# Graph network layers on eight cores: work moved off POOL, tables loaded in another order, zero products left out

### Which function is being tuned?

```python
def reference(x, adj, nodemask, ...):            # x (64, 128, 64), adj (64, 128, 128) of 0 and 1
    x = _layernorm(x + _L0(x, adj))   # mean, max, min, std over neighbours, three scalings, W_post
    x = _layernorm(x + _L1(x, adj))   # adj @ (x @ weight) + bias
    x = _layernorm(x + _L2(x, adj, nodemask))  # dilated adjacency; weighted quantiles, two-layer MLP
    x = _layernorm(x + _L3(x, adj))   # (adj + I) @ x / rowsum(adj + I)
    return x

# _L2: neighbours are ranked, some removed, and for every node and channel the neighbours'
# values are sorted; quantiles 0.25, 0.5, 0.75 are interpolated and summed with weights:
    sv = jnp.sort(vals, axis=2)
    for tau, wt in zip(TAUS, QWEIGHTS):
        agg = agg + wt * (gather(lo) * (1.0 - frac) + gather(hi) * frac)
    out = x + agg
    h = jax.nn.relu(out @ W1 + b1)
    y = h @ W2 + b2
```

### Which lines change?

POOL no longer clears the unused rows of `rowsel`, `emp`, `sgnT` and `table` (the tables come padded to 128 rows by DMA, `table` with 640 KB instead of 160), no longer builds `adjD`, centres the weights, copies `Pb` or weighs ranks 0 and 4. VectorE centres the weights and weighs all ranks. ScalarE copies `Pb`, scales it to `PD`, spreads the graph columns and fills `wmm` and `bdw`; `adjD`'s diagonal part comes from TensorE. The column of partition indices comes from a second iota on POOL. ScalarE's dummy Ln stands first in its list, ahead of its DMA issues, and a dummy Sqrt stands behind `lg`. SyncE reads the flag before it waits for the stores. Steps `wu` and `kw` are left out of `TENSOR_ORDER`, and all lists are in a new order.

```diff
 TENSOR_ORDER = """
-    wu:0@0 wu:1@0 wu:2@0 wu:3@0 wu:4@0 wu:5@0 wu:6@0 kc@0 rk@0 dg@0 dg@1 lv@0 qp@0 kc@1 rk@1 so1@0 nr@0 q1@0 qp@1 q2@0
...
-    ck@0 x2s@0 wr:1@1 kw:2@1 b1@1 b2x@1 kw:1@1 b2@1 wr:2@1 ds@0 ds@1 g2:0@1 g2:1@1 hx@0 hr:0@0 b3@1 kw:2@0 hr:4@0
-    hr:6@0 hr:8@0 hr:1@0 hr:5@0 hr:2@0 hr:3@0 hr:7@0 kw:5@0 c4@0 hx@1 kw:10@1 hr:0@1 x2s:0@1 kw:2@0 c6@0 hr:4@1 hr:6@1
-    hr:8@1 hr:1@1 hr:5@1 hr:2@1 hr:3@1 hr:7@1 x2s:1@1 c4:0@1 c4:1@1 kw:4@1 c6:0@1 kw:1@1 c6:1@1"""
+    dg@0 kc@0 rk@0 lv@0 dg@1 kc@1 rk@1 qp@0 nr@0 lv@1 so1@0 q1@0 so1@1 q2@0 nr@1 qp@1 ss@0 g0:0-0@0 g0:0-1@0 va@0
...
+    hx@0 hr:0@0 b3@1 ds@1 hr:4@0 hr:6@0 hr:8@0 hr:1@0 x2s@0 hr:5@0 hr:2@0 hr:3@0 x2s:0@1 hr:7@0 c4@0 hx@1 c6@0 hr:0@1
+    hr:4@1 hr:6@1 hr:8@1 hr:1@1 hr:5@1 hr:2@1 hr:3@1 hr:7@1 x2s:1@1 c4:0@1 c4:1@1 c6:0@1 c6:1@1"""
 SCALAR_ORDER = """
-    ld@0 rke@0 qo@0 k1@0 pm@0 rke@1 pl@0 ab@0 lg@0 ac@0 e0:0-0@0 asq@0 qo@1 e0:0-1@0 vt@0 rl@0 e0:1-0@0 k1@1 sd@0
...
-    c2e:1@0 dse@1 n2q@0 rt:2@0 n3q@0 rt:3@0 c2e:0@1 c2e:1@1 tb@0 n2q:0@1 rt:2-0@1 n2q:1@1 rt:2-1@1 n3q:0@1 rt:3-0@1
...
+    tb@0 ld@0 rg@0 rke@0 rke@1 qo@0 k1@0 pm@0 ab@0 pl@0 lg@0 ac@0 e0:0-0@0 asq@0 e0:0-1@0 vt@0 qo@1 e0:1-0@0 rl@0
...
 VECTOR_ORDER = """
...
-    so:6-12@1 so:12-18@1 so:18-24@1 so:24-30@1 so:30-36@1 so:36-42@1 so:42-48@1 wg:0@1 so:48-54@1 so:54-60@1 wg:4@1
-    nx:2@0 wg:6@1 so:60-66@1 wg:8@1 wg:1@1 wg:5@1 wg:2@1 wg:3@1 wg:7@1 nx:3@0 nx:2-0@1 nx:2-1@1 nx:3-0@1 nx:3-1@1"""
...
+    so:12-18@1 so:18-24@1 so:24-30@1 so:30-36@1 wg:7@0 so:36-42@1 so:42-48@1 so:48-54@1 wg:0@1 so:54-60@1 nx:2@0
+    wg:4@1 wg:6@1 so:60-66@1 wg:8@1 wg:1@1 wg:5@1 wg:2@1 wg:3@1 wg:7@1 nx:2-0@1 nx:2-1@1 nx:3@0 nx:3-0@1 nx:3-1@1"""
 GPSIMD_ORDER = """
-    cs@0 sk@0 ad@0 wc@0 pf@0 sk@1 odd@0 ad@1 pf@1 wgp:0@0 wgp:4@0 wgp:0@1 f3@0 wgp:4@1"""
+    cs@0 sk@0 odd@0 sk@1 f3@0"""
...
-                sp.dma_start(table[0:32, :, :, :].rearrange("p k a d -> p (k a d)"), tables).then_inc(table_in, 16)
+                sp.dma_start(table[:, :, :, :].rearrange("p k a d -> p (k a d)"), tables).then_inc(table_in, 16)
...
             def ds(t):
                 pe.wait_ge(s["Pf"], given(t))
-                pe.wait_ge(s["adjD"], given(t))
...
                 for g in range(G):
-                    last = new(cols(PQ[t.b], g), Pf[t.b][:, g, :], adjD[t.b][:, g, :])
+                    last = (add if g else new)(cols(PQ[t.b], g), Pf[t.b][:, g, :], adjT[t.b][:, g, :])
+                    last = add(cols(PQ[t.b], g), PD[t.b][:, g, :], ident)
...
+            def pf(t):
+                act.wait_ge(s["P"], given(t))
+                act.wait_ge(rows_ok, 1)
+                A(Pf[t.b][:, :, :], Pb[t.b][:, :, :], ACT.Copy)
+                for g in range(G):
+                    last = A(PD[t.b][:, g, :], Pb[t.b][:, g, :], ACT.Copy, scale=factor(t, g, DEN1))
+                last.then_inc(s["Pf"], 1)
...
             def tb(t):
                 act.wait_ge(made, 2)
-                A(unused[:, :], gt[0][:, 0, 0:1], ACT.Ln)
+                A(unused[:, 0:1], ones_row[:, 0:1], ACT.Ln)
             def lg(t):
                 act.wait_ge(den_ok, 1)
                 A(logden[:, :], den[:, :], ACT.Ln).then_inc(logs, 1)
+                A(unused[:, 1:2], unused[:, 0:1], ACT.Sqrt, bias=eps)
+            def rg(t):
+                act.wait_ge(consts_in, 16)
+                A(rowgraph[:, :, :], graph_at.unsqueeze(2).broadcast_to([128, G, 128]), ACT.Copy).then_inc(graphs_ok, 1)
+            def wx(t):
+                act.wait_ge(centred, 1)
+                act.wait_ge(made, 2)
+                A(wmm[:, :], flat(raw[:, 6:9, :]), ACT.Copy, scale=turned)
...
             def cs(t):
-                V.iota(place_f[:, :], [[1, 128]], base=0, channel_multiplier=0,
+                V.iota(place, [[1, 128]], base=0, channel_multiplier=0, allow_small_or_imprecise_dtypes=True)
+                V.iota(index_at[:, :], [[0, 1]], base=0, channel_multiplier=1,
                        allow_small_or_imprecise_dtypes=True).then_inc(index_ok, 1)
...
-                own(V.memset(rowsel[64:128, :], 0.0))
-                for b in range(TURNS):
-                    own(V.memset(emp[b][64:128, :], 0.0))
...
-                for at in (slice(32, 64), slice(64, 128)):
-                    own(V.memset(table[at, :, :, :], 0.0))
...
             def ws(t):
                 dve.wait_ge(w_rest_in, 16)
-                V.tensor_reduce(rawmean[:, :], raw, AX.X, ALU.add).then_inc(raw_sum, 1)
+                own(V.tensor_reduce(rawmean[:, :], raw, AX.X, ALU.add))
+                V.scalar_tensor_tensor(out=raw, in0=per_row(rawmean[:, :]), scalar=-1.0 / D, in1=raw, op0=ALU.mult,
+                                       op1=ALU.add).then_inc(centred, 1)
...
                 run(SYNC_ORDER, steps_of)
+                general_path(sp, steps_of, GENERAL["sync"])
                 sp.wait_ge(stored, 16 * TURNS)
-                general_path(sp, steps_of, GENERAL["sync"])
```

More of the change, by code:

```diff
@@ L68 @@
 MISC = THR + (K0 + 1) * G
[L69 to L72, removed]
+NOT_MEMBER, EPS_COL, STEP_COL, CAP_COL, ONE_COL, TURNED, LN_COL = range(MISC, MISC + 7)
+GRAPH_AT = MISC + 7
+CF = GRAPH_AT + G
 BIAS_ROWS = (0, 64, 96)
@@ L169 @@
 LAST_STEP = finished(STEPS, ENDS)
-DVE_RANKS = [r for r in sorted(range(RANKS), key=lambda r: LAST_STEP[r]) if r not in POOL_RANKS]
-LAST_RANK = DVE_RANKS[-1]
+RANK_ORDER = sorted(range(RANKS), key=lambda r: LAST_STEP[r])
+LAST_RANK = RANK_ORDER[-1]
 class Turn:
@@ new lines @@
+    g0:1-0@0 wp@0 q1@1 rk2@0 g0:1-1@0 g0:2-0@0 so2@0 g0:2-1@0 q2@1 mt@0 cr@0 g0:3-0@0 g0:3-1@0 yx@0 ptr@0 ss@1 ym:1@0
+    ymx:0@0 ym:0@0 wr:0@0 ymx:1@0 va@1 yb:0@0 yb:1@0 g0:0-0@1 rk2@1 yc:0@0 yc:1@0 g0:0-1@1 g0:1-0@1 mt@1 g0:1-1@1
+    so2@1 b1@0 g0:2-0@1 b2x@0 b2@0 g0:2-1@1 cr@1 g0:3-0@1 g0:3-1@1 yx@1 g2:0@0 ptr@1 g2:1@0 ymx:0@1 ym:0@1 ymx:1@1
+    yb:0@1 ym:1@1 yb:1@1 yc:0@1 wr:1@0 wr:2@0 yc:1@1 ck@0 b3@0 wr:0@1 wr:1@1 b1@1 b2x@1 b2@1 ds@0 wr:2@1 g2:0@1 g2:1@1
+    hx@0 hr:0@0 b3@1 ds@1 hr:4@0 hr:6@0 hr:8@0 hr:1@0 x2s@0 hr:5@0 hr:2@0 hr:3@0 x2s:0@1 hr:7@0 c4@0 hx@1 c6@0 hr:0@1
@@ new lines @@
+    hr:4@1 hr:6@1 hr:8@1 hr:1@1 hr:5@1 hr:2@1 hr:3@1 hr:7@1 x2s:1@1 c4:0@1 c4:1@1 c6:0@1 c6:1@1"""
+SCALAR_ORDER = """
+    tb@0 ld@0 rg@0 rke@0 rke@1 qo@0 k1@0 pm@0 ab@0 pl@0 lg@0 ac@0 e0:0-0@0 asq@0 e0:0-1@0 vt@0 qo@1 e0:1-0@0 rl@0
+    rk2e@0 e0:1-1@0 sd@0 pm@1 k2@0 e0:2-0@0 e0:2-1@0 wx@0 mts@0 bx@0 sg@0 e0:3-0@0 pl@1 e0:3-1@0 pte@0 ab@1 ac@1
+    yme:0@0 k1@1 asq@1 wv:0@0 yme:1@0 rl@1 vt@1 yse:0@0 yse:1@0 sd@1 e0:0-0@1 n0q@0 e0:0-1@1 rt:0@0 rk2e@1 e0:1-0@1
+    e0:1-1@1 b1e@0 k2@1 mts@1 e0:2-0@1 n1q@0 e0:2-1@1 rt:1@0 e0:3-0@1 sg@1 e0:3-1@1 e2:0@0 pte@1 e2:1@0 yme:0@1 pf@0
+    yme:1@1 yse:0@1 yse:1@1 wv:1@0 n0q@1 rt:0@1 wv:2@0 wv:0@1 b3e@0 b1e@1 n1q@1 rt:1@1 wv:1@1 wv:2@1 dse@0 e2:0@1
+    e2:1@1 pf@1 dse@1 b3e@1 c2e:0@0 c2e:1@0 n2q@0 rt:2@0 n3q@0 rt:3@0 c2e:0@1 c2e:1@1 n2q:0@1 rt:2-0@1 n2q:1@1
+    rt:2-1@1 n3q:0@1 rt:3-0@1 n3q:1@1 rt:3-1@1"""
@@ L204 @@
 SYNC_ORDER = "ld@0 st@0 st@1"
 VECTOR_ORDER = """
[L206 to L209, removed]
@@ new lines @@
+    h0:0-4@0 h0:4-8@0 ng@0 h0:8-13@0 dr@0 ws@0 f2@0 we@0 bi:1@0 tr:0-0-4@0 s2@0 h2:0-3@0 tr:0-4-7@0 tr:0-7-10@0 em@1
+    ng@1 tr:1-0-4@0 tr:1-4-7@0 tr:1-7-10@0 dr@1 we@1 h0:0-4@1 h2:3-7@0 h2:7-11@0 h0:4-8@1 h0:8-13@1 nx:0@0 tr:0-0-4@1
+    tr:0-4-7@1 s2@1 tr:0-7-10@1 h2:0-3@1 nx:1@0 r1@0 r2@0 tr:1-0-4@1 tr:1-4-7@1 h2:3-7@1 h2:7-11@1 tr:1-7-10@1
+    so:0-6@0 so:6-12@0 so:12-18@0 so:18-24@0 so:24-30@0 so:30-36@0 nx:0@1 so:36-42@0 ck@0 so:42-48@0 wg:0@0 so:48-54@0
+    nx:1@1 r1@1 r2@1 so:54-60@0 so:60-66@0 wg:4@0 wg:6@0 wg:8@0 wg:1@0 wg:5@0 wg:2@0 wg:3@0 so:0-6@1 so:6-12@1
@@ L241, in adj_kernel @@
         consts_at = sb("consts_at", [128, CF])
-        place_f = sb("place_f", [128, 128])
+        index_at = sb("index_at", [128, 1])
+        colsel = sb("colsel", [128, 2, 128], BF16)
+        unit = sb("unit", [128, D], BF16)
         ident = sb("ident", [128, 128])[:, :]
@@ L245, in adj_kernel @@
             "place", "identb", "negid", "umx", "after", "ahead"))
-        rowsel = sb("rowsel", [128, G * 128 + W0], BF16)
+        rowgraph = sb("rowgraph", [128, G, 128], BF16)
+        pcol = sb("pcol", [128, W0], BF16)
         table = sb("table", [128, K2 + RANKS, 2, D], BF16)
@@ L266, in adj_kernel @@
         logmax = sb("logmax", [128, 2, B])
-        filled = sb("filled", [SEL_ROWS, TURNS])
+        filled = sb("filled", [128, TURNS])
         all_zero = sb("all_zero", [128, 128], BF16)
-        unused = sb("unused", [128, 1])
+        unused = sb("unused", [128, 2])
         excess = sb("excess", [128, 4])
@@ L273, in adj_kernel @@
         thr = consts_at[:, THR:MISC].rearrange("p (k g) -> p k g", g=G)
-        not_member, eps, ones_f, index, ln_eps = (consts_at[:, k:k + 1] for k in (
-            NOT_MEMBER, EPS_COL, ONE_COL, INDEX, LN_COL))
-        step_at = consts_at[0:32, STEP_COL:STEP_COL + 1]
+        not_member, eps, ones_f, turned, ln_eps, step_at = (consts_at[:, k:k + 1] for k in (
```

(107 more changed lines are left out.)

21 lines of the change are left out of this document (2 added, 19 removed).

### What did one profiled run look like?

One profiled execution on the slowest core, in us unless ns is written; L12 is line 12 of the kernel. 1 busy time (PEld: TensorE's weight loads), 2 busy tenths in 40 slices (PEclk: granted clock), 3 DMA queues, 4 the chain that ended last, 5 costly groups with the idle time before them and its releaser, 6 DMA issues.

```text
span 104.9 us, 2082 instructions; the slowest of 8 cores (98.9 to 104.9 us)
## 1 busy us (share of the span) xinstructions
PE 81.6 (78%) x636; PEld 57.2 (55%) x636; DVE 74.1 (71%) x328; ACT 58.4 (56%) x195; POOL 32.4 (31%) x76
## 2 busy tenths in 40 slices
PE   5600599996959859989999998899999986993500
PEld 2100598743625548966764886584676535981400
DVE  1059737999947896714998798999999999600330
ACT  0040204899899849799966358384306401459730
POOL 5999660988867840000000000030200051000000
PEclk9999999999999999999999999999999999599855
DMA  0997000000000000000000000000000000010010
GB/s 16 192 278 185 17 0 0 3 6 0 3 0 3 0 0 0 6 0 0 0 0 3 6 0 0 0 0 6 0 3 0 3 0 6 0 50 0 0 49 20
DMA packets 1877, 2.25 MB, mean 21 GB/s; under 512 B 611, under 2 KB 1382, under 8 KB 1862
## 3 DMA queue, kind: packets, MB, share of 16 engines
q1 hardware_dynamic: 1424, 1.95, 7.2%
q10 hardware_dynamic: 438, 0.12, 0.6%
HBM read 1.80 MB, written 0.26 MB: 20 GB/s over the span
## 4 chain that ended last, share of the span: by engine, by line
DVE 41%; PE 28%; ACT 17%; DMA 5%; issue 5%; DVEq 0%; ACTq 0%
DVE slot L1618 8%; DVE hot L1618 8%; PE pna L499 6%; PE pna L496 6%; PE ring L496 5%; DMA consts_at<-consts_dram 5%; DVE drop L1474 4%; DVE hot L1486 3%; PE rest L496 3%; PE adj L499 2%; ACT sq L1088 2%; DVE ident L1367 2%; DVE ahead L1365 2%; PE adj L496 2%; PE ring L499 2%
## 5 line engine op out<-in xcount | busy, mean ns | idle before, releaser
L1273 POOL TENSOR_TENSOR slot<-slot,weigh 128x256 f32<-128x256 f32 x2 | 2.0, 989 | 37.9 <-DVEq L1625 37.9
L499 PE MATMUL ring<-all_zero 128*128 128x512 bf16 x35 | 10.7, 431 | 2.0 <-DVE all_zero L1438 1.3
L496 PE MATMUL ring<-hot,parts 128*128 128x512 bf16 (+1 forms) x48 | 11.1, 341 | 0.0
L1533 DVE TENSOR_TENSOR slot<-slot 128x32 f32<-128x32 f32 (+5 forms) x36 | 8.5, 287 | 1.8 <-ACT slot L1064 1.4
L1582 DVE RECIPROCAL st<-st 128x4 f32<-128x4 f32 (+1 forms) x10 | 1.7, 172 | 10.4 <-ACT st L1159 8.7
L1618 DVE TENSOR_TENSOR hot<-slot 128x32 f32<-128x32 f32 (+5 forms) x34 | 8.4, 282 | 0.8 <-ACT slot L1123 0.8
L1064 ACT ACTIVATE slot<-ring 128x512 f32<-128x512 f32 (+1 forms) x16 | 8.5, 536 | 0.2 <-PE ring L496 0.2
L1618 DVE TENSOR_TENSOR slot<-slot 128x32 f32<-128x32 f32 (+5 forms) x34 | 8.5, 276 | 0.0
L499 PEld LDWEIGHTS ring<-all_zero 128*128 128x128 bf16 x35 | 3.3, 109 | 5.7 <-issue 1.7
L1123 ACT ACTIVATE slot<-ring 128x384 f32<-128x384 f32 (+1 forms) x8 | 4.1, 507 | 4.0 <-PE ring L496 4.0
L496 PEld LDWEIGHTS ring<-hot,parts 128*128 128x128 bf16 x48 | 4.6, 98 | 2.9 <-DVE hot L1486 0.4
(11 more groups left out here) (263 smaller groups left out, 280.6 us busy)
## 6 DMA issues: line engine op xcount, KB each, us to landing
adjT<-adj_cols_dram SPq DMA_DIRECT2D x2, 256.0 KB, 6.3
weights<-w_rest_dram SPq DMA_DIRECT2D x1, 480.5 KB, 8.2
xT<-x_t_dram SPq DMA_DIRECT2D x2, 128.0 KB, 7.0
out_dram<-xo SPq DMA_DIRECT2D x2, 128.0 KB, 2.0
rowsel<-sel_rows_dram SPq DMA_DIRECT2D x1, 169.0 KB, 7.9
table<-tables_dram SPq DMA_DIRECT2D x1, 160.0 KB, 8.1
wpre<-w_pre_dram ACTq DMA_DIRECT2D x1, 64.0 KB, 6.8
wpre<-w_pre_dram SPq DMA_DIRECT2D x1, 64.0 KB, 7.4
```

The lines of the kernel that those rows point to most:

```text
L496: return nc.tensor.matmul(*a, start=False, stop=True, skip_group_check=True, **k)
L499: return nc.tensor.matmul(*a, start=True, stop=True, skip_group_check=True, **k)
L1273: V.tensor_tensor(ranked(t, r), ranked(t, r), weights_of(t, r), ALU.mult).then_inc(s["pool_weighed"], 1)
L1533: mark((what, t.n, h), V.tensor_tensor(dst, dst, src, ALU.max))
```

### How long did it take before?

| | before |
|---|---|
| time, median of 3 runs (range) | 106.81 us (105.57 to 106.89) |
| the profiled execution: its time, span of the slowest core | 106.68 us, 104.9 us |
| spans of the 8 cores | 98.9 to 104.9 us |
| mean granted TensorE clock, dies 0 and 1 | 0.957, 0.954 |
| busy: PE, DVE, ACT, POOL | 81.6, 74.1, 58.4, 32.4 us |
| of PE's, products of zeros | 35, mean 431 ns |
| table loads on ACT | 5, 1.28 us each |
| store of a turn, issue to landing | 2.0 us |
| HBM read | 1.80 MB |

### What was expected?

Bounds: the start to the first real product, DVE and ACT in turn to about 65 us, then the DVE sort and short steps. Terms summed to -5.0 and a little more: 101.3 us, between 97.8 and 104.8.

### Did it help?

The kernel now needs 5.7% less time.

| | before | changed |
|---|---|---|
| time, median of 4 runs (range) | 106.85 us (105.57 to 107.04) | 100.53 us (99.79 to 101.1) |
| profiled execution: its time, span of the slowest core | 106.68 us, 104.9 us | 100.54 us, 98.8 us |
| busy PE, DVE, ACT, POOL | 81.6, 74.1, 58.4, 32.4 us | 75.3, 66.4, 59.5, 10.3 us |
| table loads on ACT | 5 | 2, both ahead of 30 us |

The ratio of the changed kernel to the one before is 0.943, with a 95% interval of 0.933 to 0.953: faster. DVE is the first thing to see: it took the weighing and the centring over from POOL and is yet busy 7.7 us less.

The account below looks back on a forecast made before the run.

Parts of the forecast that it names:

- The start: Up to PE's first real product: fills dropped, constants landing near 9.8 us, degree products against 11.7 us before; 1.9 us saved.
- The half microsecond that the forecast added beyond its sum: Turn 1: beyond the sum of -5.0, "a little more where the start also shortens turn 1", giving 101.3 us.
- POOL's work off DVE in the middle: Middle: POOL's adjD, centring and copies go; turn 1's four drops fall from 2.76 to near 1.7; 2.0 us saved together.
- A table load less before 30 us: On ACT ahead of 30 us: one table load fewer saves 0.7 us.
- the loads of the tail: Tail: the table loads at 93.80 and 95.72 go; squares wait for PE until 94.6 anyway; 1.9 us saved.
- Eight products for adjD and ACT's copies: Middle: eight products for adjD instead of four, and ACT's copies, lose 0.6 us.
- the weighing on DVE: Multiplies given back to DVE cost about 1.0 us, of which POOL's disturbance of the sort returned half: 0.5 lost.
- The flag read under the store: After the last operation, a span of 3.8 us, some 2 the store: reading the flag under it saves 0.8 us.
- Zero products: Without them PE idles from 76 us; a low clock through the last ranks and the tail costs 1.2 us.

### Why was the prediction right in size and in part in reason?

The forecast was 101.3 us, the time came out at 100.53. **The main cause of the measured 6.3 us is that POOL's work no longer runs beside DVE's.** Two things show it. With that work put back into scratch memory that nobody reads, the changed kernel took 104.52 us: 4.0 slower, with DVE busy 73.0 us and not 66.4 for the same instructions. And the trace of the kernel before has it at the start: on the slowest core the constants landed at 6.31 us, DVE's operations on them fell beside POOL's fill of the lookup table, and 5.4 us passed until PE counted the links of turn 0 (the first of the two groups of graphs). On core 0, where the constants landed at 4.72, ahead of that fill, it took 2.5 us.

The 4.0 us are no exact share of the 6.3. Of them, 2.4 fall between turn 1's first norm and the end of the last hidden layer, a stretch that took 28.4 us before, 28.7 in the changed kernel and 31.1 with POOL's work put back: there the kernel before had POOL's work too and lost nothing by it, which fits that POOL took two weighings from DVE and the products of zeros held TensorE's clock. On the other hand the 2.9 us of the start (5.4 less 2.5) are not in the 4.0, as DVE's matrices were then done before the fills began.

By stage, on the slowest cores, the gain is 6.5 us between the first count of turn 0's links and turn 0's first norm (37.0 us before, 30.5 changed) and 2.3 in the tail; 1.0 is lost at the start and 1.6 between turn 0's first norm and the last hidden layer. Of the 6.5 us, POOL's work put back takes 1.8 again (32.3); the table loads in their old places, compared at the same early start, 1.1 (32.0 against 30.9); the old order of the lists 1.6 on the mean of the eight cores. That leaves about 2 us which no run takes apart. An estimate of POOL's share from these rows is 2.9 at the start and 1.8 behind it, 4.7 us, ahead of the table loads with 1.1 and 2.3 in the tail. Against these stand the constants, which landed 4.6 us later than before (10.88 against 6.31), and the zero products left out.

Point by point:

- **The start, 1.9 us saved, reached through constants that arrive at 9.8 us.** The mechanism was right: ACT issues the constants only behind the dummy Ln. They landed at 10.88, as the transfer took 7.84 us and not the 5.59 carried over from the kernel before. On the eight cores it took 5.8 to 7.8 us, and 3.3 to 6.6 with the issues first, in a kernel that reads the same 2.32 MB, which points to the later issue. PE's first product came 0.69 us earlier, but it was another one: the count of turn 0's links came at 12.71, 1.0 us later than before, and turn 0's first sorted keys at 18.4 us against 18.2. So the start saved nothing for turn 0: this step failed, as the two products compared were not the same one. The half microsecond that the forecast added beyond its sum, for a start that also shortens turn 1, has no ground either. What was not priced is the alternative: with the DMA issues ahead of the Ln the kernel took 97.03 us, so this one placement costs 3.5 us by the medians.
- **POOL's work off DVE in the middle, 2.0 us.** Right in mechanism and too small: 4.0 us by the run with that work put back, 2.4 of them in and behind the sort, where the change itself won nothing. Drop operations fell from a median of 516 ns to 246, and DVE's busy time from 74.1 to 66.4 us though it has more to do. The forecast read one row, four operations of 2.76 us, and allowed them 1.7 us; they took 0.74, 2.0 us less by themselves, and the four of turn 0 went from 1.81 to 0.73.
- **A table load less before 30 us, 0.7, and the loads of the tail, 1.9.** The tail, from the end of the last hidden layer to the last DVE operation, went from 7.3 us (93.79 to 101.06) to 5.0 (89.87 to 94.84). With the loads put back it was 7.7 us. Between two kernels with the same early start, the new places gave 3.4 us by the medians; by the traces 1.2 in the middle and 2.7 in the tail, against 0.7 and 1.9 forecast. So both terms were short; but the same move delayed the constants, which took 3.5 us, and with both undone the kernel took 100.41 us, about as long as the change itself.
- **Eight products for adjD and ACT's copies, 0.6 lost; the weighing on DVE, 0.5 lost.** Neither was measured alone. With the old order of the lists turn 1's products for adjD stood ahead of its gather, waited for the copies on ACT, and the sort stalled for 4.24 us, so their place matters more than their length.
- **The flag read under the store, 0.8 saved.** This step failed. From the end of the last DVE operation to the end of the span the kernel before took 3.84 us and the changed one 3.96; five further kernels with the early read took 3.7 to 4.0 us, and one with the late read 3.9. The gain is nil.
- **Zero products, 1.2 lost.** Right: with 24 of them put back the changed kernel took 98.93 us, 1.6 less, of which the traces place 1.0 behind the first of these products; leaving all 35 out of the kernel before cost 2.3 us or more (109.18 against 106.85). In the changed kernel the granted clock fell to 0.50 between 82 and 86 us, where it was 1.00 before and with the zeros put back.

So errors offset each other, and that the sum came so near is in part luck: POOL's load and the table loads were underrated, the flag and the start overrated.

### What carries over to other kernels?

Look at the second engine beside every slow row: where an operation takes two to five times what its twins take, and POOL runs at that moment, POOL's work is not free, even if nobody waits for it. Compare the cores: where the slowest is late at the start, look for what its late transfer collides with. Put DMA issues ahead of anything that makes their queue wait, a dummy activation above all; a dummy ahead of them cost 3.5 us here. Before dropping idle products on TensorE, read the granted clock behind the next gap; they were worth up to 1.6 us here.

### What did the runs show of the hardware that was not expected?

- The bf16 operation of 128x128 on DVE named drop took 239 to 254 ns in the changed kernel, and up to 1,259 ns before, beside a POOL sum of 1.26 us. The 128x128 ident operation took 2.33 us beside POOL's fill of table, 0.41 us on a core of the same execution where it ran ahead of that fill, and 0.28 us in the changed kernel.
- 21.2 us of POOL work (31.5 busy against 10.3) cost 4.0 us of kernel time, with no reader of its results. TensorE's mean granted clock on the slowest core was 0.916 with it and 0.944 without.
- ACT's table load took 1.28 us, and the next instruction began at once: with the table loads back in their old places, the last activation of the hidden layer ended at 87.67, the load ran 87.69 to 88.97, and the next activation started at 88.98. The Trainium skill (ScalarE: Activation LUTs, What ACT_TABLE_LOAD costs) puts the load at about 1,283 ns, which agrees, and adds a drain of about 1,380 ns for every switch, which these rows do not show: a switch cost 1.3 us here.
- The transfer of the constants took 5.8 to 7.8 us on the eight cores of the changed kernel, which issues it at 3.04 us, and 3.3 to 6.6 us when that kernel issued it at 0.73.
